# Rounding the output bias on GpSimd and opening the first output product's banks with it

## Chip, core and metric

One core of one Trainium2 chip runs the kernel as one program. The metric is the device time of one execution in microseconds, as the median of several runs. A profiled execution beside them gives the span (first to last instruction), the instructions of each engine with their times, and the clock that was granted to TensorE.

## What is computed

Cross attention with 16 heads of 64, and behind it a mixture of experts with top 2 of 8 and one shared expert. The change touches only the constants that the attention is prepared with. The reference, cut to that:

```python
q = (x @ Wq).reshape(B, Nq, h, dh)            # x: layernormed, 4 x 1024 x 256
k = (context @ Wk).reshape(B, Nk, h, dh)      # context: 4 x 64 x 192
v = (context @ Wv).reshape(B, Nk, h, dh)
scores = jnp.einsum('bqhd,bkhd->bhqk', q, k) * scale
attn = jax.nn.softmax(scores, axis=-1)
out = jnp.einsum('bhqk,bkhd->bqhd', attn, v).reshape(B, Nq, h * dh)
return out @ Wo + bo
```

The kernel uses that the context is short. It makes, once per batch, A = Wq Kᵀ (so scores = x A) and U = V Wo per head (so the output is probabilities times U). The bias bo is added to U in head 0 alone: each row of probabilities of a head sums to 1, so each output row gets bo once.

## The kernel before

Every 32-bit matrix is held as two parts, a high part rounded for TensorE and a low part that is the rest (`wvh`, `wvl`; `woh`, `wol`; `boh`, `bol`). `product` (line 1275 in the profile) makes one product as three: high by high, low by high, high by low.

The work stands in stages: a first stage that prepares A and U (the first 57 us), then one step for each of 32 tiles of tokens (attention, layernorm, routing), then steps of units of the experts, then the sums.

The first stage follows a list, `plan`, which all engines walk in the same order: two transposes of the context (C), then K(0), then for j from 0 to 7: K(j+1), A(j,0), A(j,1), with V(0) in place of K(8); then for j from 0 to 7: V(j+1), U(j,0), U(j,1). So around the change the order is V(0), A(7,0), A(7,1), V(1), U(0,0), U(0,1), V(2), U(1,0) and so on. Each entry has one PSUM bank of 512 columns (`plan_bank`). TensorE fills it; ScalarE copies it out rounded (`leave`, line 819); VectorE subtracts that from the bank to get the low part (lines 1123 to 1136). U(j, i) holds two batches side by side, each a product of 256 columns, with `vTh`, `vTl` of the values j as the stationary operand and `woh`, `wol` as the moving one.

A second list, `w_plan`, has the weights' pieces in the order in which they are split: ... V(0), O(0), V(1), O(1), V(2), O(2), V(4), O(4), V(6), O(6); V pieces belong to Wv, O pieces to Wo, and those from 2 on cover two values of j. ScalarE rounds a piece (`high`, line 825) and counts `pre_w_hi`; GpSimd subtracts (line 644) and counts `pre_w_lo`, strictly in the list's order. In front of V(j) and U(j, i) TensorE waits until `pre_w_lo` has reached the piece.

The bias takes this way: SP loads the row `bo_row`. GpSimd writes `head0_raw`, one row of 64 ones and 64 zeros. In the step V(0) ScalarE waits for both and rounds `head0` (line 857) and `boh` (line 858) ahead of letting V(0) leave its bank, and counts `bo_hi`. GpSimd makes `bol` (line 641) in front of the low part of V(1), behind a wait for `bo_hi`. TensorE adds two products of one row (lines 1424 and 1425: `head0` by `boh`, `head0` by `bol`) behind the three of each half bank of U(0,0) and U(0,1), eight in all, behind a wait for `bo_lo`.

Between O(1) and V(2) GpSimd also has the small operations of the layernorm of tiles 0 and 1 (lines 608 to 612).

Of the kernel before, what the change touches and what calls it, by code (L numbers as in the profile page):

```python
# [9 lines left out]
ALU = mybir.AluOpType  # L10
ACT = mybir.ActivationFunctionType
AX = mybir.AxisListType

P = 128
# [6 lines left out]
def wait(eng, sem, n):  # L21

    if not isinstance(n, int) or n > 0:
        eng.wait_ge(sem, n)


def xattn_moe(nc, x, ctx, Wq, Wk, Wv, Wo, bo, gate_w, gate_b, w1, b1, w3, b3, w2, b2,
              sw1, sb1, sw3, sb3, sw2, sb2, out):
    B, N, D = x.shape
    _, NK, DC = ctx.shape  # L30
# [49 lines left out]
    with stack:  # L80
# [162 lines left out]
        def f32(ap):  # L243

            return ap.bitcast(F32)
# [180 lines left out]
        def last_use(c, banks):  # L426

            return max([i + 1 for i in range(c) if plan_bank[i] in banks], default=0)
# [12 lines left out]
        def lows_before(kind, j):  # L441

            return 1 + [k == kind and a <= j < a + n for k, a, n in w_plan].index(True)
# [142 lines left out]
        def _(pool):  # L586
# [48 lines left out]
            for c, (kind, j, n) in enumerate(w_plan):  # L635
                if (kind, j) == ("V", 2):
                    for s in (-1, 0):
                        tile_step(s, s % 2)
                if (kind, j) == ("V", 1):
                    pool.wait_ge(bo_hi, 1)  # L640
                    pool.tensor_tensor(bol[0:1, :], bo_row[0:1, :], f32(boh[0:1, :]), ALU.subtract).then_inc(bo_lo, 1)
                pool.wait_ge(pre_w_hi, c + 1)
                low, raw, high = (w_piece(kind, j, n, name) for name in ("low", "raw", "high"))
                pool.tensor_tensor(low, raw, f32(high), ALU.subtract).then_inc(pre_w_lo, 1)
            tile_step(1, 1)
            pool.wait_ge(small_in, 80)
            pool.wait_ge(pre_pe, NPRE)
# [105 lines left out]
        def _(act):  # L753
# [73 lines left out]
            for c, (kind, j, i) in enumerate(plan):  # L827
                bank = ps[:, plan_bank[c], :]
                if c == NPRE - 1:
                    tile_step(0, 0)  # L830
                if kind == "C":
                    n = KC[i][1]
                    leave(c, ctxTh[0:n, i, :], ps[0:n, plan_bank[c], 0:BK]).then_inc(pre_act, 1)
                    if i == 1:
                        load_wq(1)
                        high(0)
                        high(1)
                elif kind == "K":
                    if 1 <= j <= 3 or j >= 5:
                        high(j + 1 if j <= 3 else j)  # L840
                    leave(c, qkTh[:, j % 2, :], bank).then_inc(pre_act, 1)
                elif kind == "A":
                    h = 2 * j + i
                    leave(c, Ah[:, :, :, h * NK:(h + 1) * NK].rearrange("p b k n -> p k b n"),
                          bank.rearrange("p (k b n) -> p k b n", k=KD, b=B)).then_inc(pre_act, 1)
                elif kind == "V":
                    if j == 0:
                        high(8)
                    if j <= 5:
                        high(j + 9)  # L850
                    if j == 5:
                        normed(0)
                        normed(1)
                    if j == 0:
                        act.wait_ge(wo_in, 32)
                        act.wait_ge(head0_ok, 1)
                        act.activation(head0[0:1, :], head0_raw[0:1, :], ACT.Copy)
                        act.activation(boh[0:1, :], bo_row[0:1, :], ACT.Copy).then_inc(bo_hi, 1)
                    if j == 0:
                        act.wait_ge(vT_zero, 2)  # L860
                    for half, r in halves:
                        last = leave(c, vTh[half, j % 2, :, r, :],
                                     ps[half, plan_bank[c], 0:BK].rearrange("p (b n) -> p b n", b=B))
                    last.then_inc(pre_act, 1)
                else:
                    leave(c, Uh[:, 2 * i:2 * i + 2, j, :], bank.rearrange("p (b d) -> p b d", b=2)).then_inc(pre_act, 1)
# [399 lines left out]
        def _(pe):  # L1266
            PARTS = ((0, 0), (1, 0), (0, 1))

            def product(out, stationary, moving, n, more=False):


                last = None
                for k in range(n):
                    for i, (a, b) in enumerate(PARTS):
                        last = pe.matmul(out, stationary(k, a), moving(k, b), start=(k == 0 and i == 0),  # L1275
                                         stop=(k == n - 1 and i == len(PARTS) - 1 and not more))
                return last


# [101 lines left out]
            for c, (kind, j, i) in enumerate(plan):  # L1381
# [15 lines left out]
                if kind == "C":  # L1397
                    pe.wait_ge(ctx_in, 16)
                    lo, n = KC[i]
                    for r in range(2):  # L1400
                        last = pe.transpose(ps[0:n, plan_bank[c], r * P:(r + 1) * P], ctx_sb[:, r, lo:lo + n], ident[:, :])
                elif kind in "KV":
                    if kind == "K":
                        pe.wait_ge(wq_in[2 * j // NJ], 16)
                        for k in range(KD):
                            pe.transpose(bank[:, k * P:(k + 1) * P], wq_sb[:, k, cols], ident[:, :])
                    if (kind, j) == ("K", 0):
                        warm(8)
                    pe.wait_ge(pre_w_lo, lows_before(kind, j))
                    pe.wait_ge(pre_dve, 2)  # L1410
                    w = (wkh, wkl) if kind == "K" else (wvh, wvl)
                    out = bank[:, D:D + BK] if kind == "K" else bank[:, 0:BK]
                    last = product(out, lambda k, part: w[part][0:KC[k][1], k, cols],
                                   lambda k, part: (ctxTh, ctxTl)[part][0:KC[k][1], k, :], len(KC))
                else:
                    pe.wait_ge(pre_w_lo, lows_before("O", j))
                    pe.wait_ge(pre_dve, number["V", j, 0] + 1)
                    for b in range(2):
                        last = product(bank[:, b * D:(b + 1) * D],
                                       lambda _, part: (vTh, vTl)[part][:, j % 2, 2 * i + b, :, :].rearrange("p a n -> p (a n)"),  # L1420
                                       lambda _, part: (woh, wol)[part][:, j, :], 1, more=j == 0)
                        if j == 0:
                            pe.wait_ge(bo_lo, 1)
                            pe.matmul(bank[:, b * D:(b + 1) * D], head0[0:1, :], boh[0:1, :], start=False, stop=False)
                            last = pe.matmul(bank[:, b * D:(b + 1) * D], head0[0:1, :], bol[0:1, :], start=False, stop=True)
                last.then_inc(pre_pe, 1)
            pe.wait_ge(pre_dve, last_use(NPRE, (1, 2)))
            tile_step(1, 1)
# [101 lines left out]
```

## Time and profile before

| | |
|---|---|
| median of 3 runs | 720.87 us (719.5 to 721.56) |
| the profiled execution | 721.85 us |
| its span | 720.0 us |
| mean granted clock of TensorE | 0.973 of 2.4 GHz |
| TensorE busy (products) | 667.5 us, 93% |
| VectorE busy | 530.1 us, 74% |
| GpSimd busy | 425.2 us, 59% |
| ScalarE busy | 393.9 us, 55% |

How to read it: the shares are means over stages with different limits, so a change is judged in its own stage. The page lists engines as PE (TensorE's products), PEld (its loads of the stationary operand), DVE (VectorE), ACT (ScalarE), POOL (GpSimd) and SP (SyncE). L1275 is line 1275 of the kernel. What an instruction writes stands left of `<-`, what it reads right of it. In brackets behind an instruction is the time for which its engine was idle before it, and the engine, tile and line that ended the wait, as far as it can be inferred; "issue" names none.

### The profile page before, as it was taken

What the parts mean: (1) busy time and instruction counts of PE and PEld (TensorE: products, weight loads), DVE (VectorE), ACT (ScalarE), POOL (GpSimd) and SP (SyncE); (2) the same over time, 40 slices, a digit from 0 to 9 for tenths busy, and PEclk for the clock granted to TensorE, in tenths of its full rate; (3) what the DMA queues carried; (4) which work ended last, traced back from release to release, by engine and by line L of the source; (5) the groups of instructions that cost most, each with busy time, mean ns of one, the idle gap of its engine ahead of it and who ended that gap; (6) DMA issues with size and microseconds to landing.
All of it is one profiled execution on the core that took longest, in us unless ns stands there. A gap on an engine that the chain in (4) does not pass through costs nothing.

```text
span 720.0 us, 16792 instructions
## 1 busy us (share of the span) xinstructions
PE 667.5 (93%) x4662; PEld 625.4 (87%) x4663; DVE 530.1 (74%) x1072; ACT 393.9 (55%) x1251; POOL 425.2 (59%) x489
## 2 busy tenths in 40 slices
PE   8896789999999999976899999999999999999976
PEld 7795579998898789875798999999999999999966
DVE  5665688888987888768999766666666666666795
ACT  5685578777677668656643344444444444444422
POOL 5424565454568678665364357777777777775390
PEclk9888999999999999996999999999999999999998
DMA  8302223345537887547631335544444444455793
GB/s 245 82 15 61 72 82 103 103 126 166 168 82 131 177 150 123 139 109 128 130 75 38 82 55 76 75 74 73 73 73 73 73 73 73 73 102 95 191 412 137
DMA packets 77044, 79.03 MB, mean 110 GB/s; under 512 B 21738, under 2 KB 70228, under 8 KB 76980
## 3 DMA queue, kind: packets, MB, share of 16 engines
q1 hardware_dynamic: 56932, 53.66, 29.5%
q0 software_dynamic: 15760, 18.96, 16.3%
q10 hardware_dynamic: 4288, 5.64, 2.3%
q8 instruction: 30, 0.49, 0.3%
q14 instruction: 34, 0.28, 0.2%
HBM read 47.22 MB, written 31.01 MB: 109 GB/s over the span
## 4 chain that ended last, share of the span: by engine, by line
PE 71%; DVE 10%; issue 7%; POOL 5%; DMA 3%; ACT 3%; SPq 0%; DVEq 0%; ACTq 0%; POOLq 0%
PE ps L1275 58%; PE ps L1482 4%; PE ps L1337 3%; DMA xin<-in_x 2%; PE ps L1474 2%; DVE uv L1201 1%; PE ps L1321 1%; POOL prob L630 1%; DVE hTl L1188 1%; DVE w13l L1159 1%; POOL slots_scratch L677 1%; PE ps L1306 1%; POOL rs L621 1%; ACT prob L805 1%; PE ps L1376 1%
## 5 line engine op out<-in xcount | busy, mean ns | idle before, releaser
L734 POOL DMA_INDIRECT acc_scratch<-yrow,slots x71 | 112.8, 1588 | 72.3 <-ACT yrow L930 56.0
L930 ACT ACTIVATE yrow<-ps,slots 128x256 f32<-128x256 f32 x71 | 33.7, 474 | 147.8 <-PE ps L1275 147.8
L1275 PE MATMUL ps<-AU,pTh 128*128 128x256 f32 x512 | 99.9, 287 | 0.0
L1201 DVE TENSOR_TENSOR uv<-ps,b 128x704 f32<-128x704 f32 x71 | 63.3, 891 | 47.2 <-PE ps L1275 47.2
L1275 PE MATMUL ps<-w13h,uxTh 128*128 x284 | 97.8, 344 | 0.0
L1275 PE MATMUL ps<-AU,xTh 128*128 128x512 f32 x256 | 96.4, 421 | 0.3 <-DVE xTl L1070 0.3
L677 POOL DMA_INDIRECT slots_scratch<-record,slot x64 | 67.9, 1061 | 40.8 <-DMA slots_scratch<-record,slot 27.3
L1275 PE MATMUL ps<-w13h,uxTl 128*128 x284 | 91.6, 322 | 0.0
L1275 PE MATMUL ps<-w13l,uxTh 128*128 x284 | 91.3, 321 | 0.0
L727 POOL DMA_INDIRECT xrow<-xn_scratch,slots x71 | 70.2, 989 | 26.3 <-issue 19.2
L1275 PEld LDWEIGHTS ps<-AU,pTh 128*128 128x128 f32 x512 | 81.2, 188 | 0.0
L805 ACT ACTIVATE prob<-ps,nmax 128x64 f32<-128x64 f32 x256 | 76.3, 337 | 6.3 <-DVE nmax L1058 6.3
L630 POOL TENSOR_TENSOR prob<-prob,hinv 128x1024 f32<-128x1024 f32 x32 | 61.0, 1905 | 24.8 <-DVE hinv L1036 23.4
L1275 PE MATMUL ps<-AU,pTl 128*128 128x256 f32 x256 | 72.1, 282 | 0.0
L1275 PE MATMUL ps<-w2h,hTh 128*128 x213 | 63.1, 296 | 0.1
L1275 PE MATMUL ps<-w2l,hTh 128*128 x213 | 60.3, 283 | 0.0
L1204 DVE TENSOR_TENSOR hid<-uv 128x352 f32<-128x352 f32 x103 | 57.5, 558 | 3.5
L1275 PE MATMUL ps<-w2h,hTl 128*128 x213 | 60.0, 282 | 0.0
L805 ACT ACTIVATION_READ_ACCUMULATOR prob<-ps,nmax 128x1 f32 x256 | 59.2, 231 | 0.0
L1183 DVE TENSOR_TENSOR uxTl<-ps,uxTh 128x256 fp32r<-128x256 f32 x71 | 30.1, 424 | 39.2 <-ACT uxTh L949 39.1
L1188 DVE TENSOR_TENSOR hTl<-ps,hTh 128x384 fp32r<-128x384 f32 x103 | 57.2, 555 | 0.4 <-ACT hTh L954 0.4
L1275 PEld LDWEIGHTS ps<-AU,xTh 128*128 128x128 f32 x256 | 49.3, 193 | 9.3 <-DVE xTl L1070 0.5
(237 smaller groups left out, 1979.5 us busy)
## 6 DMA issues: line engine op xcount, KB each, us to landing
sums<-acc_scratch SPq DMA_DIRECT2D x16, 512.0 KB, 10.6
w_raw<-in_L_ffn_w SPq DMA_DIRECT2D x16, 352.0 KB, 4.6
xin<-in_x SPq DMA_DIRECT2D x32, 128.0 KB, 3.0
xres<-in_x SPq DMA_DIRECT2D x32, 128.0 KB, 3.0
acc_scratch<-x SPq DMA_DIRECT2D x32, 128.0 KB, 2.2
xn_scratch<-xn SPq DMA_DIRECT2D x32, 128.0 KB, 2.8
xn2T_scratch<-xn2T SPq DMA_DIRECT2D x32, 128.0 KB, 3.6
xrow<-xn2T_scratch SPq DMA_DIRECT2D x32, 128.0 KB, 4.1
```

Source lines behind the costliest of these rows:

```text
L630: pool.tensor_tensor(heads, heads, hinv[:, p, :].unsqueeze(2).to_broadcast([P, HEADS, NK]), ALU.mult).then_inc(norm_ok, 1)
L677: pool.indirect_dma_start(slots_dram, bass.IndirectOffsetOnAxis(ap=slot[:, k, t:t + 1], axis=0), record[:, t, k, :], None).then_inc(scat_o ...
L727: pool.indirect_dma_start(xrow[:, m, :], None, xn2_dram, bass.IndirectOffsetOnAxis(ap=slots[:, u, 0:1], axis=0)).then_inc(gather_in[m], 16)
L734: pool.indirect_dma_start(acc_dram[u % 2], bass.IndirectOffsetOnAxis(ap=slots[:, u, 0:1], axis=0), yrow[:, m % YRING, :], None, compute_op ...
L805: act.activation(prob[:, p, h * NK:(h + 1) * NK], ps[:, s_bank(p) + h // 8, h % 8 * NK:(h % 8 + 1) * NK], ACT.Exp, bias=nmax[:, p, h - HS: ...
L930: act.activation(yrow[:, y, :], ps[:, 6 + m % 2, 0:D], ACT.Copy, scale=slots[:, bass.ds(u, 1), 1].bitcast(F32)).then_inc(y_ok, 1)
L1183: dve.tensor_tensor(uxTl[:, p, :], xT, f32(uxTh[:, p, :]), ALU.subtract).then_inc(uxTl_ok, 1)
L1188: dve.tensor_tensor(hTl[:, :], ps[:, 5, 0:H3], f32(hTh[:, :]), ALU.subtract).then_inc(hTl_ok, 1)
L1201: dve.tensor_tensor(uv[:, :, :], ps[:, 1 + 2 * p:3 + 2 * p, 0:H], bias, ALU.add).then_inc(bias_ok, 1)
L1204: dve.tensor_tensor(hid[:, p, 0:H], uv[:, 0, :], uv[:, 1, :], ALU.mult).then_inc(z_ok, 1)
L1275: last = pe.matmul(out, stationary(k, a), moving(k, b), start=(k == 0 and i == 0), stop=(k == n - 1 and i == len(PARTS) - 1 and not more))
L1482: last = pe.transpose(ps[:, 5, k * P:(k + 1) * P], hid[:, p, k * P:(k + 1) * P], ident[:, :])
```

## The change

The two roundings of `head0` and `boh` leave ScalarE and go to GpSimd as additions of a row of zeros, behind the low part of O(0); the subtraction for `bol` follows them there, from its place in front of V(1). TensorE no longer adds the bias behind each half bank. It opens the banks of U(0,0) and U(0,1) with it: two single-row products of 512 columns for each, in which the row of 256 is read twice; the products of values follow without a start flag. For that it waits, ahead of U(0,0), for `bo_lo` and for both banks.

```diff
                 if (kind, j) == ("V", 2):
                     for s in (-1, 0):
                         tile_step(s, s % 2)
-                if (kind, j) == ("V", 1):
-                    pool.wait_ge(bo_hi, 1)
-                    pool.tensor_tensor(bol[0:1, :], bo_row[0:1, :], f32(boh[0:1, :]), ALU.subtract).then_inc(bo_lo, 1)
                 pool.wait_ge(pre_w_hi, c + 1)
                 low, raw, high = (w_piece(kind, j, n, name) for name in ("low", "raw", "high"))
                 pool.tensor_tensor(low, raw, f32(high), ALU.subtract).then_inc(pre_w_lo, 1)
+                if (kind, j) == ("O", 0):
+                    pool.wait_ge(head0_ok, 1)
+                    pool.wait_ge(zeros_ok, 1)
+                    pool.wait_ge(wo_in, 32)
+                    pool.tensor_tensor(head0[0:1, :], head0_raw[0:1, :], zeros[0:1, 0:P], ALU.add).then_inc(bo_hi, 1)
+                    pool.tensor_tensor(boh[0:1, :], bo_row[0:1, :], zeros[0:1, 0:D], ALU.add).then_inc(bo_hi, 1)
+                    pool.wait_ge(bo_hi, 2)
+                    pool.tensor_tensor(bol[0:1, :], bo_row[0:1, :], f32(boh[0:1, :]), ALU.subtract).then_inc(bo_lo, 1)
...
-                    if j == 0:
-                        act.wait_ge(wo_in, 32)
-                        act.wait_ge(head0_ok, 1)
-                        act.activation(head0[0:1, :], head0_raw[0:1, :], ACT.Copy)
-                        act.activation(boh[0:1, :], bo_row[0:1, :], ACT.Copy).then_inc(bo_hi, 1)
...
-            def product(out, stationary, moving, n, more=False):
+            def product(out, stationary, moving, n, begun=False):
                 last = None
                 for k in range(n):
                     for i, (a, b) in enumerate(PARTS):
-                        last = pe.matmul(out, stationary(k, a), moving(k, b), start=(k == 0 and i == 0),
-                                         stop=(k == n - 1 and i == len(PARTS) - 1 and not more))
+                        last = pe.matmul(out, stationary(k, a), moving(k, b), start=(k == 0 and i == 0 and not begun),
+                                         stop=(k == n - 1 and i == len(PARTS) - 1), skip_group_check=begun)
                 return last
...
                 else:
+                    if (j, i) == (0, 0):
+                        pe.wait_ge(bo_lo, 1)
+                        wait(pe, pre_dve, last_use(c, (plan_bank[c + 1],)))
+                        for n in range(2):
+                            for a, part in enumerate((boh, bol)):
+                                pe.matmul(ps[:, plan_bank[c + n], :].rearrange("p (b d) -> p b d", b=2), head0[0:1, :],
+                                          part[0:1, :].unsqueeze(1).to_broadcast([1, 2, D]), start=a == 0, stop=False,
+                                          skip_group_check=True)
                     pe.wait_ge(pre_w_lo, lows_before("O", j))
                     pe.wait_ge(pre_dve, number["V", j, 0] + 1)
                     for b in range(2):
                         last = product(bank[:, b * D:(b + 1) * D],
                                        lambda _, part: (vTh, vTl)[part][:, j % 2, 2 * i + b, :, :].rearrange("p a n -> p (a n)"),
-                                       lambda _, part: (woh, wol)[part][:, j, :], 1, more=j == 0)
-                        if j == 0:
-                            pe.wait_ge(bo_lo, 1)
-                            pe.matmul(bank[:, b * D:(b + 1) * D], head0[0:1, :], boh[0:1, :], start=False, stop=False)
-                            last = pe.matmul(bank[:, b * D:(b + 1) * D], head0[0:1, :], bol[0:1, :], start=False, stop=True)
+                                       lambda _, part: (woh, wol)[part][:, j, :], 1, begun=j == 0)
```

## Rows read from the trace of the kernel before

**Rows 1.** The chain of waits, 0 to 90 us: start us, us, what.
```profile
26.53 2.04 issue
```

**Rows 2.** Timeline of TensorE, 18 to 48: start us, us, engine, line, operation [idle before].
```profile
26.11 0.28 PE L1376 MATMUL ps<-qkTl,qkTh 64*128 64x256 f32 x2
28.57 0.35 PE L1275 MATMUL ps<-ctxTh,wvh 96*128 96x256 f32 x1 [2.19 <-issue]
...
30.11 0.41 PE L1275 MATMUL ps<-wol,vTh 128*128 128x256 f32 x1
30.45 0.58 PE L1424 MATMUL ps<-boh,head 1*128 1x256 f32 x1
...
31.56 0.41 PE L1275 MATMUL ps<-woh,vTl 128*128 128x256 f32 x1
...
36.16 0.58 PE L1275 MATMUL ps<-ctxTh,wvh 96*128 96x256 f32 x1
```

**Rows 3.** Timeline of GpSimd, 10 to 62.
```profile
22.09 0.74 POOL L644 TENSOR_TENSOR wol<-wo_raw,woh 128x256 fp32r<-128x256 f32 x1 [1.26 <-ACT woh L825]
27.07 0.71 POOL L641 TENSOR_TENSOR bol<-bo_row,boh 1x256 fp32r<-1x256 f32 x1 [4.24 <-ACT boh L858]
27.75 0.72 POOL L644 TENSOR_TENSOR wvl<-wv_raw,wvh 96x256 fp32r<-96x256 f32 x1
...
29.13 0.18 POOL L608 TENSOR_TENSOR rs<-mv,eps 128x1 f32<-128x1 f32 x1
...
31.45 1.27 POOL L644 TENSOR_TENSOR wvl<-wv_raw,wvh 96x512 fp32r<-96x512 f32 x1
```

**Rows 4.** Timeline of ScalarE, 10 to 62.
```profile
23.59 0.41 ACT L825 ACTIVATE wvh<-wv_raw 96x256 fp32r<-96x256 f32 x1
...
25.57 0.42 ACT L825 ACTIVATE woh<-wo_raw 128x256 fp32r<-128x256 f32 x1
...
26.40 0.29 ACT L857 ACTIVATE head<-head_raw 1x128 fp32r<-1x128 f32 x1
...
26.91 0.75 ACT L819 ACTIVATE vTh<-ps 64x256 fp32r<-64x256 f32 x2
...
44.08 0.62 ACT L825 ACTIVATE wvh<-wv_raw 96x512 fp32r<-96x512 f32 x1
44.60 0.75 ACT L819 ACTIVATE vTh<-ps 64x256 fp32r<-64x256 f32 x2
45.37 1.09 ACT L819 ACTIVATE AU<-ps 128x512 fp32r<-128x512 f32 x2
46.35 0.63 ACT L825 ACTIVATE woh<-wo_raw 128x512 fp32r<-128x512 f32 x1
```

**Rows 5.** Timeline of VectorE, 10 to 62.
```profile
27.75 0.86 DVE L1132 TENSOR_TENSOR vTl<-ps,vTh 64x256 fp32r<-64x256 f32 x2 [1.23 <-ACT vTh L819]
```

**Rows 6.** Windows: stretch, length, PE busy (count), granted clock, DMA share, GB/s.
```profile
25.46:28.88 3.42, 1.23 (x15) 1.00 0.89 313
28.88:32.29 3.41, 3.41 (x15) 0.51 0.07 21
...
39.11:42.53 3.42, 3.42 (x18) 0.50 0.01 2
...
66.42:69.83 3.41, 2.47 (x7) 0.51 0.00 0
```

**Rows 7.** Timeline of TensorE further on, 48 to 90.
```profile
49.65 0.35 PE L1275 MATMUL ps<-woh,vTh 128*128 128x256 f32 x1 [0.88 <-DVE vTl L1132]
...
61.06 0.39 PE L1275 MATMUL ps<-AU,xTl 128*128 128x512 f32 x1
61.29 0.63 PE L1275 MATMUL ps<-AU,xTh 128*128 128x512 f32 x2
...
67.36 0.66 PE L1306 MATMUL ps<-ident,xn 128*128 128x128 f32 x2 [3.61 <-DVE xTl L1070]
...
81.35 1.16 PE L1337 MATMUL ps<-ident,prob 128*128 128x128 f32 x8 [2.91 <-DVE pTl L1080]
```

## The prediction

> **What bounds the kernel now.** I read the page first: TensorE is the busiest engine over the span, but an average says nothing of the stretch in which the change lies. So I looked for the touched lines in the view by tile, found them between 22 and 36 us of the span, and read the chain of waits there, then the timelines of TensorE, GpSimd, ScalarE and VectorE side by side, then the granted clock of the stretch.
>
> The chain of waits [rows 1] runs through TensorE in this stretch: 2.04 us of plain waiting from 26.53, and then products from 28.57 on. The timeline of TensorE [rows 2] shows the wait as a pause: its last product of A starts at 26.11 and ends by 26.39, the first product of V(1) starts at 28.57, after 2.19 us idle. "issue" as releaser names nobody, so I asked which of the waits in front of V(1) ends last. The code has three: the bank (free, last used eight steps earlier), the context's low part (done at the very start), and `pre_w_lo`, the low part of the weights of V(1). GpSimd's timeline [rows 3] shows that low part at 27.75, the next operation behind the bias's low part of line 641, which starts at 27.07 after 4.24 us idle, released by ScalarE's `boh`. An entry that starts at 27.75 and lasts 0.72 ends at 28.47, 0.10 before TensorE goes on. So a 1-row bias operation, which no one needs before U(0,0), holds the low part of V(1) back, because GpSimd takes its instructions in order. Its own input comes late for the same reason: ScalarE rounds `head0` and `boh` behind three roundings of weights, at 26.40 [rows 4].
>
> The second cost in the stretch is the clock. Up to 28.88 the granted clock is 1.00 (2.4 GHz); then it is 0.50 (1.2 GHz) for 13.65 us, of which the first and the last stretch are shown, and returns at 42.5 [rows 6]. What TensorE did just before it fell was the pause of 2.19 us [rows 2]. At half clock TensorE is the bound up to 42.5: V(1) starts at 28.57, but V(2) only at 36.16 [rows 2], which is 7.59 us for one step with its bias.
>
> **The change part by part.**
>
> *Removed from ScalarE*: two 1-row roundings. They start at 26.40 and the next instruction at 26.91 [rows 4], so 0.51 us goes. Everything behind them on ScalarE (V(0) leaving its bank, then A(7), then the weights `woh` of step 2) comes 0.51 us earlier. VectorE's `vTl` of V(0), which U(0,0) waits for, starts at 27.75 now [rows 5] and at 27.24 after, and ends at 28.10 rather than 28.61.
>
> *Added on GpSimd*, behind the low part of O(0), which ends at 22.09 + 0.74 = 22.83 [rows 3]: `head0` (1x128), `boh` (1x256), a wait for both, and `bol` as before. The trace has the 1x256 subtraction at 0.71 us on GpSimd [rows 3]; no 1x128 with two inputs is there. Its bounds are 0.18 (128x1, [rows 3]) and 0.71; I take 0.45, by size between them. Sum: 0.45 + 0.71 + 0.07 for the wait (a guess, bounds 0 and 0.2) + 0.71 = 1.94, so the bias parts are ready at 24.8, bounds 24.5 and 25.2. The waits for `wo_in`, `head0_ok` and `zeros_ok` cost nothing: SP has passed the same wait on `wo_in` and issued loads behind it before 20 us, and the two fills lie in the first 4 us. What is queued behind on GpSimd is the low part of V(1) (input ready at 23.59 + 0.41 = 24.0 [rows 4], ends at 25.5 with the 0.72 of now), that of O(1) (input ready at 25.57 + 0.42 = 25.99 [rows 4], ends at 26.8), then the two steps of the first layernorms, which take 31.45 - 29.13 = 2.32 us [rows 3] and so end at 29.1, and the low part of V(2), 1.27 us [rows 3], at 30.35. TensorE needs V(1) at 26.39: 0.9 us of slack covers the new work on GpSimd. Had it no cover, its whole 1.94 us would be lost.
>
> Of this the Trainium skill, "GPSIMD Engine Reference", section "Elementwise — side-by-side cycle accounting", speaks against the change: it has GpSimd about twice as slow as VectorE on operations with two inputs. The trace agrees in kind, 0.71 us on GpSimd. By that rule the rounding gets dearer than on ScalarE, and the sum stays the same as long as the 0.9 us of slack is there.
>
> *TensorE.* V(1) starts at 26.4 in place of 28.57, so 2.17 us of the pause goes. Its six products take 0.72 us at full clock and end at 27.15. In front of U(0,0) now come the wait for `bo_lo` (met at 24.8), the bank of U(0,1) (long free) and four products of one row by 512 columns. A 512-column product is 0.23 us at full clock, the distance from 61.06 to 61.29 [rows 7]; for single rows I see only 256 columns at half clock. There a half bank with its two single-row products takes 31.56 - 30.11 = 1.45 us between the neighbouring full products, against 0.43 for two ordinary distances: 1.02 us for the pair, 0.51 each, 0.30 above the 0.21 that the columns take, of which about a half is the change of the stationary [rows 2]. So a wide one costs 0.23 to 0.53 at full clock; I take 0.31, and 4 x 0.31 = 1.25 us, bounds 0.9 and 2.1. The removed side is 8 x 0.51 = 4.1 us at half clock. The new group ends at 28.4, 0.2 us behind the moment at which `vTl` is ready (28.1 + 0.1): so nearly all of it lies in the wait for `vTl`, and 0.2 us of it on the path.
>
> *What follows.* U(0,0) and U(0,1), 12 products of 256 columns at 0.12 (half of the 0.23), end at 29.85. The next wait is V(2)'s low part at 30.35: a new pause of about 0.6 us. The clock fell behind a pause of 2.19 us; a pause of 0.88 us before 49.65 was followed by full clock [rows 7], and the new one is nearer to that, so I take the clock to stay at 1.00. V(2) starts at 30.45 instead of 36.16. From here ScalarE sets the pace at full clock: rounding of weights 0.52, V leaving 0.77, U leaving 0.98, the distances from 44.08 over 44.60 and 45.37 to 46.35 [rows 4], 2.27 us a step. Walking it forward: V(2) leaves at 31.35, V(3) at 33.85, V(4) at 36.1. Before, V(4) leaves at 44.60 [rows 4]. The gain is 8.5 us, and from V(4) on the clock was full in the kernel before as well, so the rest runs alike.
>
> As a sum against now: pause 2.2, and between V(1) and V(4) 44.60 - 28.57 = 16.0 before against 36.1 - 26.4 = 9.7 after, 6.3; together 8.5. Of these 6.3 us some 4.1 are the bias products at half clock and the rest the ordinary products at half clock, less the new pause and ScalarE as next bound.
>
> *Behind the stage.* All loads that come later wait for semaphores of this chain (the first one behind `xn`), so they move with it; no load of fixed time is in the way. The first tiles' steps are passed hand to hand between ScalarE, VectorE and GpSimd, and go at the same speed. The 8.5 us therefore reach the end whole. The profiled execution is 721.85 us with a span of 720.0; it lies 1.0 above the median of 720.87. Its span would be 711.5, and the median 720.87 - 8.5 = 712.4.
>
> **The rivals.**
>
> *The clock falls all the same* (10%). For it: all the single-row products of now run at 0.50, and the clock is not back at 1.00 until 6.3 us after the last of them. Against it: TensorE is busy without a break from 26.4 to 29.85. If it falls at 28.9, the twelve U(0) products take 0.21 instead of 0.12, and V(2) starts at 31.1; V and U are 3.8 us a step (18 x 0.213), so V(4) starts on TensorE at 38.7 and leaves ScalarE by 40.0. Gain 4.6, 716.3 us. With half clock for only 6.83 us, as from 66.42 on, it is 5.9, 715.0.
>
> *The clock moves against the kernel further on* (14% for a small loss). TensorE has pauses of 3.61 and 2.91 us before 67.36 and 81.35 [rows 7]; the first is followed by half clock from 66.42 [rows 6], the second by none. Moved 8.5 us, the second may be the one that lets the clock fall. The hold seen at 66.42 is 6.83 us long; half of it, 3.4 us, is the most that it costs, and the products' readers come up to 5 us later, so I expect 1 to 3: 713.4 to 715.8. The other way round, a fall that now is there may be missed, for up to 1 us of gain (711.4).
> The Trainium skill, "TensorE: Matmul & The Clock Gate", section "The HAM clock gate", says that the monitor behind the clock runs free of the kernel's start. By it such a move would come and go between runs. The traces can't tell yet.
>
> *Slower than before* (3%): the same mechanism at its dearest. If the moved work met two further holds of the length seen at 28.88 (13.65 us each), both with TensorE on the chain, they would cost 2 x 6.8 = 13.65 us and give 726.0. It decides from 17 us of added half clock, all of it on the chain, and from 21 for a slowdown beyond 0.3%; the tiles' stage from 98 us on keeps TensorE busy, which speaks against it.
>
> *The change doesn't do what it says* (3%): another wait holds V(1) where it is, a DMA or the bank. Then only the 4.1 us of bias products less 2.5 for four wide ones at half clock are left, and nothing of the pause: about 719.3.
>
> **How the numbers follow.** Forecast 70%, clock falls 10%, later clock 14%, no pause removed 3%, slower 3%. The likeliest case alone spans 710.5 to 714.4 (bounds of the wide products, of the new pause and of ScalarE's pace). With the two clock rivals it is 709.5 to 716.6. A change of 0.3% is 2.2 us, about what a measurement of this kernel can tell from none: faster by more 93%, within it 4%, slower by more 3%.
>
> **What would show it.** The first product of V(1) at 26.4 with no pause before it; four products of 1x512 ahead of U(0,0), ending at 28.4; granted clock 1.00 from 20 to 50 us; V(2)'s first product at 30.4 behind GpSimd; V(4) leaving at 36; the first scores product of tile 1 about 8.5 us earlier. What would make it wrong: half clock after 28.9, or a wait of TensorE for `bo_lo`; or a further fall of the clock between 75 and 90 us.

## The result and the profile after

The changed kernel takes 712.54 us in the median of 4 runs (711.68 to 713.17), beside 720.18 us before (4 runs): ratio 0.9914, with a 95% interval of 0.989 to 0.9938. Timed again later, it took 712.97 us (6 runs) beside 719.2 (17 runs): 0.9895 [0.9858, 0.9933]. One of these 17 times of the kernel before, 727.0 us, lies more than 1.5% above its fastest and is left out of the ratio. I had expected 8 to 9 us of gain from the second timing; by its medians it is 6.2. The profiled execution is 712.95 us with a span of 711.2, against 721.85 and 720.0: 8.8 us of span.

The timeline of TensorE in the changed kernel answers to [rows 2]:

```profile
26.07 0.39 PE L1275 MATMUL ps<-ctxTh,wvh 96*128 96x256 f32 x1
...
26.98 0.49 PE L1421 MATMUL ps<-boh,head 1*128 1x512 f32 x1
27.31 0.39 PE L1421 MATMUL ps<-bol,head 1*128 1x512 f32 x1
27.55 0.39 PE L1421 MATMUL ps<-boh,head 1*128 1x512 f32 x1
27.78 0.39 PE L1421 MATMUL ps<-bol,head 1*128 1x512 f32 x1
28.10 0.39 PE L1275 MATMUL ps<-woh,vTh 128*128 128x256 f32 x1
...
30.24 0.36 PE L1275 MATMUL ps<-ctxTh,wvh 96*128 96x256 f32 x1 [0.46 <-DVE vTl L1132]
```

V(1) starts without a pause at 26.07 (28.57 before). The four wide products stand between it and U(0,0), and V(2) follows at 30.24 (36.16 before). In this execution the whole stage runs 0.25 us earlier than in the profile of before, already at V(0); I leave that out where I compare moments.

GpSimd, for [rows 3]:

```profile
21.88 0.73 POOL L641 TENSOR_TENSOR wol<-wo_raw,woh 128x256 fp32r<-128x256 f32 x1 [1.25 <-ACT woh L830]
22.57 0.45 POOL L646 TENSOR_TENSOR head<-head_raw,zeros 1x128 fp32r<-1x128 f32 x1
22.99 0.73 POOL L647 TENSOR_TENSOR boh<-bo_row,zeros 1x256 fp32r<-1x256 f32 x1
23.80 0.72 POOL L649 TENSOR_TENSOR bol<-bo_row,boh 1x256 fp32r<-1x256 f32 x1
24.49 0.73 POOL L641 TENSOR_TENSOR wvl<-wv_raw,wvh 96x256 fp32r<-96x256 f32 x1
...
28.85 1.28 POOL L641 TENSOR_TENSOR wvl<-wv_raw,wvh 96x512 fp32r<-96x512 f32 x1
```

The low part of V(1) now ends at 25.22, 0.85 us ahead of its product. ScalarE, for [rows 4]: V(0), V(4) and V(7) leave their banks at

```profile
26.16 0.76 ACT L824 ACTIVATE vTh<-ps 64x256 fp32r<-64x256 f32 x2
...
35.94 0.76 ACT L824 ACTIVATE vTh<-ps 64x256 fp32r<-64x256 f32 x2
...
43.42 0.77 ACT L824 ACTIVATE vTh<-ps 64x256 fp32r<-64x256 f32 x2
```

and VectorE, for [rows 5], makes the low part of V(0) at

```profile
27.03 0.86 DVE L1132 TENSOR_TENSOR vTl<-ps,vTh 64x256 fp32r<-64x256 f32 x2 [0.74 <-ACT vTh L824]
```

The windows, for [rows 6] (stretch, length, PE busy, granted clock, DMA share, GB/s):

```profile
25.00:30.00 5.00, 4.78 (x37) 1.00 0.75 237
30.00:35.00 5.00, 4.76 (x40) 1.00 0.02 6
35.00:40.00 5.00, 5.00 (x40) 1.00 0.01 4
```

They show full clock up to 40 us, and it stays so to the end of the stage (up to 57.5 us), where the kernel before had 13.65 us of half clock.

To compare kernels whose stage starts at slightly different moments, I use one measure from here on: the time from V(0) leaving its bank to V(7) leaving it, both on ScalarE. It is 52.04 - 26.91 = 25.1 us before and 43.42 - 26.16 = 17.3 after (17.2 in the second profile). The 7.9 us between them, 0.5 us that ScalarE gains ahead of V(0), and the 0.25 make the 8.6 us by which every later step up to 230 us comes earlier.

### The profile page after: what moved, and what is told of

Read it like the earlier page. It is cut to its first block, busy times and chain, and to the rows that moved or that the text cites. A ratio compares the mean times of both kernels' runs of the same rounds, so it can differ in the third digit from the quotient of the medians.

```text
span 711.2 us, 16785 instructions
## 1 busy us (share of the span) xinstructions
PE 662.2 (93%) x4658; PEld 621.5 (87%) x4659; DVE 530.5 (75%) x1072; ACT 393.6 (55%) x1249; POOL 424.8 (60%) x491
## 4 chain that ended last, share of the span: by engine, by line
PE 68%; DMA 8%; issue 7%; DVE 5%; POOL 5%; ACT 4%; SPq 3%; ACTq 0%; DVEq 0%; POOLq 0%
PE ps L1275 54%; DMA slots_scratch<-record,slot 6%; PE ps L1486 3%; PE ps L1337 3%; PE ps L1478 2%; POOL slots_scratch L682 2%; SPq L551 2%; PE ps L1321 2%; SPq L552 1%; PE ps L1306 1%; PE ps L1376 1%; DMA wk_raw<-in_L_xattn_Wk 1%; PE ps L1363 1%; DMA xrow<-xn_scratch,slots 1%; POOL prob L630 1%
```

## The experiments

The experiments undo the change in parts and then take the clock apart. One table ahead; each ratio is against the kernel before on the same chip.

| kernel | pause ahead of V(1) | single-row products | half clock in the stage | V(0) to V(7) | median | ratio [95%] |
|---|---|---|---|---|---|---|
| before | 2.19 us | 8, spread | 13.65 us | 25.1 us | 719.2 to 720.2 | 1 |
| e1_pool_only | none | 8, spread | 10.24 | 23.2 | 717.86 | 0.9974 [0.9939, 1.001] |
| e3_bol_later | none | 8, spread | 6.83 | 21.7 | 717.69 | 0.9969 [0.9941, 0.9996] |
| e4_filler | filled | 8, spread | 6.83 | 22.3 | 717.04 | 0.9957 [0.993, 0.9985] |
| e2_pe_only | 2.20 | 4, in a group | 6.83 | 21.3 | 716.91 | 0.9959 [0.9926, 0.9992] |
| e5_pause_no_singles | 2.19 | none | 6.83 | 20.7 | 714.58 | 0.9927 [0.99, 0.9955] |
| e10_filler_full_rows | filled | 8 of 128 rows | none behind V(0) | 19.1 | 714.03 | 0.9923 [0.9899, 0.9947] |
| e8_full_rows | none | 8 of 128 rows | none | 17.6 | 713.03 | 0.9918 [0.9891, 0.9946] |
| e11_scalar_rounding | none | 4, in a group | none | 17.7 | 713.15 | 0.9898 [0.9863, 0.9933] |
| e9_eight_first | none | 8, in a group | none | 17.2 | 712.21 | 0.9907 [0.9869, 0.9945] |
| after, again | none | 4, in a group | none | 17.2 | 712.97 | 0.9895 [0.9858, 0.9933] |
| e6_no_bias | none | none | none | 17.2 | 711.18 | 0.9871 [0.9833, 0.991] |
| e7_ln_later | none | 4, in a group | none | 16.7 | 712.55 | 0.9888 [0.9847, 0.993] |

The measure of the stage is from one profile each and sharp to a tenth; the medians are not, with intervals of 0.5 to 0.8% from end to end. Each kernel but the changed one was profiled once, and the moments at which the clock falls are not the same in each execution (57.5 us in one profile of the changed kernel, 59.9 and 73.6 in the other). So a single pair of traces that differ in a fall is weaker than it looks. What carries the readings below is that they agree: in the six kernels with the pause of 2.2 us or with single-row products spread over the half banks the clock fell between V(0) and V(7), in the eight profiles with neither (seven kernels, the changed one twice) it did not.

### e1_pool_only: the GpSimd part alone

```diff
-                if (kind, j) == ("V", 1):
-                    pool.wait_ge(bo_hi, 1)
-                    pool.tensor_tensor(bol[0:1, :], ...).then_inc(bo_lo, 1)
...
+                if (kind, j) == ("O", 0):
+                    ... head0, boh, bol on GpSimd, as in the change
```

> The kernel before with only the GpSimd part of the change: head0, boh and bol are made on GpSimd behind the low part of O(0); the bias stays eight single-row products of 256 columns behind the half banks. My theory (the gain is the pause in front of V(1) and the half clock behind it): no pause, V(1) at 26.1 to 26.4, granted clock 1.00 from 20 to 50 us; the eight single-row products at full clock cost about 0.25 us each on the path, so V(2) starts near 31.6 and the kernel is 7.3 us faster than before (713). Rival one (single-row products alone let the clock fall): the clock goes to 0.50 near 29 us all the same, gain 4 us or less. Rival two (the eight products are the gain): under 3 us.

Measured: the pause ahead of V(1) is gone, as my theory had it, and the clock falls at 29.8 all the same, as rival one had it. Timeline of TensorE in this kernel:

```profile
28.22 0.35 PE L1275 MATMUL ps<-woh,vTh 128*128 128x256 f32 x1 [0.98 <-DVE vTl L1132]
...
28.74 0.38 PE L1424 MATMUL ps<-boh,head 1*128 1x256 f32 x1
...
29.72 0.49 PE L1424 MATMUL ps<-boh,head 1*128 1x256 f32 x1
30.01 0.41 PE L1425 MATMUL ps<-bol,head 1*128 1x256 f32 x1
```

and its windows (columns as above):

```profile
25.00:30.00 5.00, 4.02 (x31) 0.98 0.84 244
30.00:35.00 5.00, 5.00 (x18) 0.50 0.01 4
```

The product at 29.72 is the first slow one. Ahead of it were two pairs of single-row products and 0.98 us of waiting for `vTl`. The gain is 1.9 us by the stage and within the noise by the median, not 7.3. My theory fell here: to take the pause of 2.2 us away isn't enough. A wait of 0.98 us is left in this kernel, so it alone doesn't single out the products; e4_filler and e8_full_rows part the two.

### e2_pe_only: the TensorE part alone

```diff
+                    if (kind, j) == ("V", 1):
+                        pool.wait_ge(bo_hi, 1)
+                        pool.tensor_tensor(bol[0:1, :], ...).then_inc(bo_lo, 1)
...          (to the changed kernel: roundings back on ScalarE, bol in front of V(1))
```

> The kernel before with only the TensorE part of the change: the banks of U(0,0) and U(0,1) are opened by four single-row products of 512 columns; the roundings stay on ScalarE and bol in front of V(1) on GpSimd. My theory: the pause of 2.2 us in front of V(1) is there, the clock falls at 28.9, and four products at half clock (about 0.53 us each) take the place of eight of 0.51: gain 2 us (718), up to 5 if the clock returns earlier than 42.5. Rival (the smaller bias work is the gain): 6 us or more.

```profile
29.62 0.36 PE L1275 MATMUL ps<-ctxTh,wvh 96*128 96x256 f32 x1 [2.20 <-issue]
...
30.98 0.79 PE L1421 MATMUL ps<-boh,head 1*128 1x512 f32 x1
31.58 0.62 PE L1421 MATMUL ps<-bol,head 1*128 1x512 f32 x1
```

The pause is there and the clock falls, at 29.8, for 6.83 us in place of 13.65. The stage gains 3.9 us, within the 2 to 5 expected. So by the stage the two halves of the change are worth 1.9 and 3.9 us by themselves and 7.9 together (by the medians 1.9 and 2.9, and 6.2 to 7.6 together): neither alone keeps the clock.

### e3_bol_later: only the queue on GpSimd

```diff
-                if (kind, j) == ("V", 1):        # ahead of the low part
+                if (kind, j) == ("O", 1):        # behind the low part
                     pool.wait_ge(bo_hi, 1)
                     pool.tensor_tensor(bol[0:1, :], ...).then_inc(bo_lo, 1)
```

> The kernel before with one move: GpSimd makes bol behind the low part of O(1) and not in front of that of V(1). Nothing is made cheaper; only what is queued behind the wait for boh changes. My theory (the queue on GpSimd is the cause): V(1) starts at 26.4, then a pause of about 1.5 us until vTl of V(0) is there at 28.7. If that pause leaves the clock at 1.00, the gain is 6 to 7 us (714); if not, 3 us. Rival (ScalarE's 0.5 us for the two roundings is what counts): under 1 us.

```profile
28.73 0.36 PE L1275 MATMUL ps<-woh,vTh 128*128 128x256 f32 x1 [1.47 <-DVE vTl L1132]
...
31.20 0.52 PE L1424 MATMUL ps<-boh,head 1*128 1x256 f32 x1
```

V(1) starts at 26.28 straight behind A(7), so the cause of the pause is what I took it for: the wait for `boh` in front of V(1) in GpSimd's queue, not ScalarE's half a microsecond. A wait of 1.47 us for `vTl` follows, and the clock falls at 31.3, in the fifth single-row product, for 6.83 us. Gain 3.4 us by the stage: the "if not, 3 us" branch.

### e4_filler: the pause filled with work

```diff
+                    if (kind, j) == ("V", 1):
+                        for _ in range(18):
+                            pe.transpose(bank[:, 0:P], ident[:, :], ident[:, :])
                     pe.wait_ge(pre_w_lo, lows_before(kind, j))
```

> The kernel before with 18 transposes of the identity put in front of TensorE's wait for the low part of V(1), into V(1)'s own bank, which the product then overwrites. The pause stays as long as it was (V(1) at 28.6), but TensorE works through it (about 2.0 us). My theory (the fall of the clock comes from the pause and costs more than the pause itself): granted clock 1.00 up to 50 us, gain 5 to 6.3 us (715). Rival one (the single-row products behind the pause hold the clock down by themselves): it falls in or behind them, gain under 2 us. Rival two (only the time of the pause counts): no gain.

```profile
27.12 2.19 PE L1411 MATMUL ps<-ident 128*128 128x128 f32 x18
29.35 0.38 PE L1275 MATMUL ps<-ctxTh,wvh 96*128 96x256 f32 x1
...
33.54 0.46 PE L1427 MATMUL ps<-boh,head 1*128 1x256 f32 x1
33.80 0.41 PE L1428 MATMUL ps<-bol,head 1*128 1x256 f32 x1
```

```profile
26.00:33.50 7.50, 7.46 (x57) 6.05 (x55) 4.96 (x10) 5.40 (x14) 5.26 (x10) 1.00 0.44 150
33.50:40.00 6.50, 6.50 (x30) 6.24 (x30) 2.92 (x5) 3.90 (x8) 2.96 (x4) 0.51 0.00 1
```

(Here the columns behind the length are PE, PEld, DVE, ACT and POOL busy.) TensorE is busy 7.46 of 7.50 us, at full clock, and then the clock falls amid the last pair of single-row products. This is rival one in its mechanism, and the pause can't have done it. Up to there the fill did help: the clock held 4.0 us longer than before, counted from V(0), and the stage gained 2.8 us, more than the "under 2" that the rival had.

### e5_pause_no_singles: the pause without the products

The eight bias products are left out on TensorE (the output lacks the bias); the roundings and `bol` stay where they were.

> The kernel before without the eight bias products on TensorE (the bias is not added); the roundings and the wait on GpSimd stay as they were, so the pause in front of V(1) stays at 2.2 us. My theory: the clock falls at 28.9 as before, since the pause is there; without single-row products TensorE has only full products behind it, and the clock returns sooner than after 13.65 us, after 6.8 us if they had held it down. Gain 4.1 us from the missing products plus 2 to 3 us from the earlier return: 6 to 7 us (714). Rival (single-row products caused the fall): clock 1.00 throughout, gain 6 us with no half clock at all in the stage. Second rival (the hold has nothing to do with them): 13.65 us again, gain 4 us or less.

```profile
28.40 0.36 PE L1275 MATMUL ps<-ctxTh,wvh 96*128 96x256 f32 x1 [2.19 <-issue]
```

```profile
25.00:30.00 5.00, 2.81 (x26) 0.95 0.83 240
30.00:35.00 5.00, 4.07 (x20) 0.50 0.04 12
35.00:40.00 5.00, 5.00 (x37) 0.87 0.00 2
```

The clock falls with no single-row product anywhere, at 29.5, so the pause sufficed by itself here; and it returns after 6.83 us and not 13.65. That is my theory of this run, and together with e4 it makes two causes, each enough in this place. The gain is 4.4 us by the stage and 4.6 by the median, less than the 6 to 7 I had expected; I had added the 4.1 us of the products and the earlier return as if they were two things, though most of the products' cost is half clock itself.

### e8_full_rows and e10_filler_full_rows: the same products with 128 rows

```diff
-                            pe.matmul(bank[:, b * D:(b + 1) * D], head0[0:1, :], boh[0:1, :], start=False, stop=False)
+                            pe.matmul(bank[:, b * D:(b + 1) * D], head0[:, :], boh[:, :], start=False, stop=False)
...          (all rows of head0, boh and bol but the first are zero; e8 on e1_pool_only, e10 on e4_filler)
```

> As e1_pool_only, with the same eight bias products in the same places, but each of 128 rows: head0, boh and bol are used whole, and all rows except the first are zero. Count, columns and order are those of e1_pool_only; only the rows that a product uses change. Theory one (products of one row don't keep the clock up, whatever time they take): the granted clock stays at 1.00 from 20 to 50 us, V(0) to V(7) leaving their banks takes 17.6 to 18.7 us (23.2 in e1_pool_only, 17.3 in the changed kernel), gain 6 to 7 us over before. Theory two (what counts is the 1.0 us pause and the order of the products): the clock falls near 30 us as in e1_pool_only, 22 to 23 us.

> As e4_filler (the kernel before, the pause in front of V(1) filled with 18 transposes), with the eight bias products of 128 rows, all but the first zero. In e4_filler TensorE was never idle and the clock fell all the same, at 33.7 us, amid the single-row products. Theory one (one-row products do it): granted clock 1.00 from 20 to 50 us, V(0) to V(7) in 19 us (bound by GpSimd's low part of V(2)), gain 5 us over before. Theory two (anything else, such as the transposes not keeping the clock up): it falls again, 22 us.

Timeline of TensorE and windows of e8_full_rows:

```profile
28.19 0.35 PE L1278 MATMUL ps<-woh,vTh 128*128 128x256 f32 x1 [0.98 <-DVE vTl L1135]
...
28.62 0.28 PE L1427 MATMUL ps<-boh,head 128*128 128x256 f32 x1
28.74 0.28 PE L1428 MATMUL ps<-bol,head 128*128 128x256 f32 x1
...
29.21 0.28 PE L1427 MATMUL ps<-boh,head 128*128 128x256 f32 x1
```

```profile
25.00:30.00 5.00, 4.02 (x37) 1.00 0.71 240
30.00:35.00 5.00, 5.00 (x42) 1.00 0.02 5
```

The wait of 0.98 us, the count, the columns and the order are those of e1_pool_only, and the clock holds. In e10_filler_full_rows too it stays at 1.00, in one stretch of 40 us over the stage,

```profile
21.80:62.00 40.20, 34.41 (x267) 1.00 0.25 66
```

and V(0) to V(7) takes 19.1 us, as expected. The transposes of e4_filler, which are here too, are thereby no cause of its fall. So it was the one row, seen twice, each time against a twin that differs, beside a few fills and a wait for them in the first microseconds, only in it. Two pairs of single profiles are not proof against luck: in that of e10_filler_full_rows the clock had already been at half from 18.2 to 21.6, ahead of V(0), where in e4_filler, with the same products up to there, it had not. The repeated times speak for the reading in the first pair (six times of e8_full_rows from 711.0 to 715.4 us, nine of the ten of e1_pool_only from 716.6 up, on another chip) and leave the second open (711.8 to 718.7 against 714.5 to 720.6). A second effect goes with it: a half bank with its bias takes 29.72 - 28.74 = 0.98 us at full clock in e1, and 29.21 - 28.62 = 0.59 in e8, 4 x 0.39 = 1.6 us in all. The other 4 of the 5.6 us between e1 and e8 are the clock.

### e9_eight_first: eight in the place of the four

```diff
-                                pe.matmul(ps[:, plan_bank[c + n], :]..., head0[0:1, :], part[0:1, :]....to_broadcast([1, 2, D]), ...)
+                            for b in range(2): ...
+                                    pe.matmul(ps[:, plan_bank[c + n], b * D:(b + 1) * D], head0[0:1, :], part[0:1, :], ...)
```

> The changed kernel, with the four opening products of 512 columns made as eight of 256 columns in the same place, ahead of U(0,0). It parts the two things that the change does on TensorE: the place (in the wait for vTl) and the number. They take 8 x 0.22 = 1.8 us instead of 1.1. Theory one (the place counts, and the time in single rows stays short): clock at 1.00, V(0) to V(7) in 17.6 to 18.1 us, 0.5 us slower than the changed kernel. Theory two (the number of single-row products brings the clock down): half clock from about 30 us, over 20 us.

In this kernel part of the bias is missing from the output: its relative error is 0.11, where leaving the whole bias out gives 0.17 (e6_no_bias). That fits a second start flag in a bank that takes back the opening of the bank's first half; which part is missing was not looked at. The work on TensorE and its order are as described.

```profile
27.71 0.27 PE L1422 MATMUL ps<-bol,head 1*128 1x256 f32 x1
27.83 0.28 PE L1422 MATMUL ps<-boh,head 1*128 1x256 f32 x1
```

The clock stays at 1.00 and the stage takes 17.2 us, the same as with four. In a row, single-row products of 256 columns follow each other at 0.12 us. The group of eight takes 28.63 - 27.49 = 1.14 us up to the first product of U(0,0), as long as the four wide ones (1.12), and not the 1.8 I expected. On TensorE the change works by the place of the products, not by their number. Wide ones are needed only for the start flags.

### e11_scalar_rounding: the roundings left on ScalarE

```diff
+                if (kind, j) == ("O", 1):
+                    pool.wait_ge(bo_hi, 1)
+                    pool.tensor_tensor(bol[0:1, :], ...).then_inc(bo_lo, 1)
...          (to the changed kernel: head0 and boh rounded on ScalarE in the step V(0), as before)
```

> The changed kernel with the roundings of head0 and boh left on ScalarE in the step V(0), as before, and bol behind the low part of O(1) on GpSimd: both cures for the clock (no pause of 2.2 us, single-row products in one group ahead of U(0,0)), but nothing moved from ScalarE to GpSimd. Theory one (the move to GpSimd is only one way to get the wait out of the queue): a pause of about 0.7 us ahead of the opening group at 27.8, granted clock 1.00 up to 50 us, V(2)'s low part 1.0 us later than in the changed kernel, V(0) to V(7) leaving in 17.5 to 18 us, gain 6.5 to 7.5 us over before. Theory two (the rounding has to leave ScalarE): the pause and the later bias bring the clock down again, over 20 us, gain 3 us or less.

```profile
27.40 0.46 PE L1421 MATMUL ps<-boh,head 1*128 1x512 f32 x1 [0.60 <-issue]
...
30.97 0.35 PE L1275 MATMUL ps<-ctxTh,wvh 96*128 96x256 f32 x1 [0.80 <-DVE vTl L1132]
```

Full clock from 20 to 50 us and 17.7 us for the stage, within the 17.5 to 18 expected. With the 0.5 us that ScalarE doesn't save ahead of V(0), the move of the roundings to GpSimd is worth about 1.0 us in the first stage (the medians, 713.15 and 712.97, don't tell it); taking `bol` out of the way and the bias products together is worth the rest.

### e6_no_bias and e7_ln_later: what is left

> The changed kernel without the bias: no rounding of head0 and boh, no bol, no opening products (the bias is not added). It is the floor for anything that could still be done to the bias. My theory: the four opening products lie in TensorE's wait for vTl and GpSimd's work has 1 us of slack, so nothing is gained over the changed kernel, 0 to 0.3 us. Rival: GpSimd's 1.9 us or the 1.0 us of the opening products still lie on the path, gain 1 us or more over the changed kernel.

In e6_no_bias the roundings, `bol` and the opening products are left out (the output lacks the bias). The stage takes 17.2 us, as with the bias: it is hidden entirely. The medians differ by 1.8 us (711.18 against 712.97), with intervals that overlap widely. The profiled spans differ too, 710.9 against 712.4, but far behind the stage: of the falls of the clock that both kernels have, the one at 694.8 us in the changed kernel's second profile is missing here, and there 1.7 us come in. Nothing ties that to the bias.

```diff
-                if (kind, j) == ("V", 2):
+                if (kind, j) == ("O", 4):
                     for s in (-1, 0):
                         tile_step(s, s % 2)
```

> The changed kernel with one more move on GpSimd: the small layernorm operations of the first two tiles (2.3 us) go behind the low part of V(4), from in front of that of V(2). My theory: the low part of V(2) is ready by 28, the pause of 0.46 us in front of V(2) goes, but ScalarE is the bound from there (2.27 us a step), so that the gain over the changed kernel is 0.2 to 0.5 us, hardly to be told. Rival: the pause is passed on in full, 0.5 us or more; or the low part of O(4) comes late behind the moved work, and the kernel is slower by up to 1 us.

The pause in front of V(2) is gone, and the stage takes 16.7 us, 0.5 to 0.6 less than the changed kernel (16.69 against 17.24 and 17.26). That is the whole pause of 0.46 us passed on, so the rival's lower bound is met as well as my upper one. It is the fastest stage of all, with the bias in place; its median, 712.55 us beside 712.97, can't be told from that of the changed kernel.

## Why the prediction came out as it did

*The pause and who causes it*: right. V(1) starts behind A(7) as soon as GpSimd's queue lets it, and e3_bol_later shows it with one instruction moved.

*GpSimd's new work*: forecast 1.94 us; measured 24.49 - 22.57 = 1.92, with 0.45 for `head0` as taken. It is hidden, with 0.85 us of slack where 0.9 was forecast.

The rule of the Trainium skill, "GPSIMD Engine Reference", section "Elementwise — side-by-side cycle accounting", that two-input operations are slower there than on VectorE, changed nothing, as weighed. The trace agrees with it at a shape that both engines have: two inputs of 128x512 take 1.28 us on GpSimd (the low part of a weight) and 0.68 on VectorE (that of A and U). That the rounding gets dearer than on ScalarE is another comparison, and rows show it: `boh` took 0.73 us in place of ScalarE's 0.40, on an engine with room.

*The opening products*: forecast 1.25 us at 0.31 each; measured 28.10 - 26.98 = 1.12, at 0.23 each and a longer first one. The term was over-sized a little, since I carried a surcharge over from interleaved products, where it belongs to the change between one row and 128 (e9_eight_first has none within the group). The prediction put about half of that surcharge down to the change of the stationary operand; that was wrong, as in e8_full_rows the stationary changes in the same places and the products follow at 0.12 us throughout.

The Trainium skill, "TensorE: Matmul & The Clock Gate", section "Back-to-back issue gap", has about 216 ns for an isolated product of 512 columns at full clock, and about 131 ns in a real stream of loads and products. The trace has 0.23 us inside this group, near the first and not the second, and the trace decides.

*The new pause*: forecast 0.6 us in front of V(2), measured 0.46. *ScalarE as next bound*: V(4) leaves at 35.94 + 0.25 = 36.2, forecast 36.1.

*The clock*: the outcome was right (1.00 through the stage), the reason only half. The step that failed is the one that put the fall to the pause alone: "The clock fell behind a pause of 2.19 us; a pause of 0.88 us before 49.65 was followed by full clock [rows 7], and the new one is nearer to that". By it, e1 and e4 would have held the clock. They didn't: single-row products spread over the half banks bring it down with TensorE never idle (e4), the pause brings it down without any of them (e5), and in the kernel before, which has both, it stayed down twice as long as with the pause alone (13.65 against 6.83 us). What sets that length isn't shown: e3_bol_later, with a wait of 1.47 us and all eight products, had 6.83 us too, and e1_pool_only, with one of 0.98, had 10.24. Nor does the length of a pause decide by itself: in the kernel before one of 2.91 us ahead of 81.35 [rows 7] was followed by no fall. The argument that I set against the rival, that TensorE would be busy without a break, carries nothing by itself, since busy is what e4 was. The forecast held because the change takes both causes away: it also packs the single-row products into 1.1 us. I had counted that part only as products saved.

*The sum*: 8.5 us forecast; 8.6 at the end of the stage and 8.8 of span in the profile; 7.6 and 6.2 us in the two pairs of medians. The split given (2.2 for the pause, 6.3 behind it) describes where time went, not what each cure brings, which is 1.9 and 3.9 us alone and 7.9 together.

That the median of 712.54 us came within 0.2 us of the forecast 712.4 is luck in part: the gain by these medians is 7.6 us, 0.9 less than forecast, and the kernel before was itself 0.7 us faster in the final median (720.18) than in the one that the forecast started from (720.87).

The medians show less than the profile. The profiled execution of before lies 1.7 us above the median of its set (721.85 against 720.18), that of the changed kernel 0.4 above its own. The times of the kernel before in these sets reach from 715.8 to 725.1 us, at mean granted clocks from 0.968 to 0.983, those of the changed kernel from 711.3 to 714.1 at 0.977 to 0.982. That some executions of before lose the clock for less long than the profiled one (0.973) would explain the 1 to 2 us; in which stage they do, no trace here shows, so it stays argued.

*Behind the stage*: the steps come 8.6 us earlier up to 230 us, unchanged. Then single events add and take. At the start of a later tile VectorE waits for an input load, first in before, then in after:

```profile
238.97 0.43 DVE L1045 BATCH_NORM_STATS2 st<-xin 128x6 f32<-128x256 f32 x1 [2.60 <-DMA xin<-in_x]
```

```profile
228.04 0.43 DVE L1045 BATCH_NORM_STATS2 st<-xin 128x6 f32<-128x256 f32 x1 [0.45 <-DMA xin<-in_x]
```

so the lead grows to 10.9 us. Near the end of the tiles the second rival shows itself, though not between 75 and 90 us where I looked for it: in the chains of waits the same 24 products take, before and after,

```profile
317.19 2.98 PE ps L1275 x24
```

```profile
306.12 4.48 PE ps L1275 x24
```

because the clock is at half from 306.7 to 310.1 in the changed kernel. What TensorE did ahead of that fall was the same in both kernels, a pause first in before, then in after,

```profile
316.58 0.61 PE L1321 MATMUL ps<-gateT,xn2T 128*128 128x8 f32 x4 [1.35 <-ACT xn2T L773]
```

```profile
305.51 0.61 PE L1321 MATMUL ps<-gateT,xn2T 128*128 128x8 f32 x4 [1.36 <-ACT xn2T L778]
```

and then the 24 products; only in after did the clock fall at them. That gives back 1.5 us, within the 1 to 3 that the rival priced, and a later wait for a gather 0.9: 8.8 in the end. The prediction had the 8.5 us reach the end whole because loads move with the chain. They did not reach it whole: the input load gave 2.3 us, and the clock and the gather took nearly as much back. That these cancel is luck.

In the second profile of the changed kernel this fall is missing, one at 343.2 us stands in its place, and the span is 7.6 us shorter than before. Short falls stand at 59.9 and 73.6 in place of that at 57.5; the lead at 90 us, 8.0, is what the stage gives, so they cost nothing.

That fits the Trainium skill, "TensorE: Matmul & The Clock Gate", section "The HAM clock gate": its monitor runs free of the kernel. By it such places move from execution to execution; two profiles of one kernel do show them moved.

## What to carry to other kernels

Don't scatter products of one row (a bias, a sum over ones) between full ones: put them in one group where TensorE waits anyway, or give them all rows with zeros, which made them cheaper here (0.12 us each against 0.31). Look in an in-order engine's queue for a small operation with a late input ahead of one that others wait for; here one such 0.7 us operation made a 2.2 us pause. And when the granted clock falls, take the suspected causes away one at a time: two were at work, and each half of the change alone was worth at most half of what both gave. Then ask whether the fall comes in every execution: here it moved between executions of one kernel.

## What the hardware showed that I had not expected

A TensorE that is busy 7.46 of 7.50 us can lose its full clock; it did so where part of its work was in products of one row (e4_filler), and not with the same products on 128 rows (e10_filler_full_rows), in one profile of each. A single-row product of 256 columns takes 0.12 us at full clock among its like; a pair of them between full-row products adds 0.98 - 0.36 = 0.62 us to a half bank (e1_pool_only), 0.31 each. And the output of e9_eight_first fits a start flag on one half of a bank that undoes an accumulation opened, and not yet finished, on the other half.
